# A WKV and feed-forward kernel: two combinations read PSUM, row statistics two rows at once, norms on GpSimd, weights as a strided view

### What does this kernel compute?

```python
x = x + wkv(time_decay, time_first, k=layernorm(x), v=ctx)
h = einsum('bsd,fd->bsf', layernorm(x), W1)          # F = 1024
q = clip(round(h / 0.1), -32768, 32767)
a = gelu(q * 0.1)
x = x + einsum('bsf,df->bsd', a, W2)
# wkv, for each channel: w = -exp(time_decay), u = time_first
#   y_t = (past_num + exp(u + k_t) * v_t) / (past_den + exp(u + k_t))
#   past = exp(w) * past + exp(k_t) * (v_t, 1)
```

### What does the change do?

- The groups are of 2, 4, 4, 4 and 2 sequences.
- The combination of state and own term reads the own term from the PSUM banks. The scaled copy on ScalarE is gone; the scale of time_first is moved into exp(-u) for the past and into the logarithm's scale and the exponential's bias. The logarithm and the exponential run on each half of the channels.
- Row statistics: one instruction takes two rows with their elements interleaved, and its statistics of the even and of the odd elements are those of the two rows. The aggregation is gone, and GpSimd makes variance, negated mean, inverse root and shift from them.
- The second norm's normalisation runs on GpSimd.
- ScalarE writes both the fp16 high part and the f32 form of z from PSUM, by halves, and VectorE makes the low part from PSUM. GpSimd's pass for the high part is gone.
- The bf16 weights are the upper 16-bit words of the f32 weights, read with a stride; the two rounding passes are gone.
- All four looks at the weights run on ScalarE. `numden` has two buffers. In each program the attention work is placed at other values of f, listed here with the core of the diff.

```diff
-    AT = dict(last_v=3, turn_y=0, turn_z=5, turn_second=1, turn_first=5,
-              add_attention=0, normalise=3, z_low=7, combine_first=2, scan_second=0, combine_second=3,
-              newton=6, divide=7, scan_first=5,
-              scale_first=0, scale_second=2, guess=4, copy_z=4,
-              root=3, product=6, z_high=6)
+    AT = dict(scan_first=0, attention=1, scan_second=2, add_ffn=5, z_low=5, newton=6, divide=7,
+              norm=2, product=5, last_v=7,
+              guess=3, copy_z=4,
+              turn_y=0, turn_second=1, turn_z=4, turn_first=6)
...
-    SIZES = (3, 4, 4, 3, 2)
+    SIZES = (2, 4, 4, 4, 2)
...
+        def z_bank(g, h):
+            return ps_yz[:, h * GT:h * GT + SIZES[g] * T]
+        def z_half(tile, g, h):
+            gt = SIZES[g] * T
+            return tile[g % 2][:, h * gt:(h + 1) * gt]
...
+        def high_words(weights):
+            return weights.bitcast(BF16).rearrange("p (n e) -> p n e", e=2)[:, :, 1]
...
-            def root1(g):
-                pool.wait_ge(var1_ready, g + 1)
-                PL.tensor_tensor(rstd1[:, batches(g)], ve1[:, batches(g)], minus_half[:, 0:SIZES[g]],
-                                 ALU.pow).then_inc(rstd1_ready, 1)
+            def moments_of(k, g, st):
+                b = batches(g)
+                PL.tensor_scalar(ve[:, k, b], st[:, b, 2], 1.0 / C, EPS, ALU.mult, ALU.add).then_inc(moments[k], 1)
+                PL.tensor_scalar(nmean[:, k, b], st[:, b, 1], -1.0, 1.0, ALU.mult, ALU.mult).then_inc(moments[k], 1)
+                pool.wait_ge(moments[k], 2 * (g + 1))
+                PL.tensor_tensor(rstd[:, k, b], ve[:, k, b], minus_half[:, 0:SIZES[g]],
+                                 ALU.pow).then_inc(rooted[k], 1)
+                pool.wait_ge(rooted[k], g + 1)
+            def norm1(g):
+                b = batches(g)
+                pool.wait_ge(stats1, g + 1)
+                moments_of(0, g, st1)
+                PL.tensor_tensor(nmr1[:, b], nmean[:, 0, b], rstd[:, 0, b], ALU.mult).then_inc(nmr1_ready, 1)
             def times_v(g):
                 b = batches(g)
                 pool.wait_ge(e_ready, g + 1)
                 pool.wait_ge(v_in[g], 16)
                 PL.tensor_tensor(ev_nat[:, b, :], e_nat[:, b, :], ev_nat[:, b, :], ALU.mult).then_inc(ev_ready, 1)
-            def root2(g):
-                pool.wait_ge(var2_ready, g + 1)
-                PL.tensor_tensor(rstd2[:, batches(g)], ve2[:, batches(g)], minus_half[:, 0:SIZES[g]],
-                                 ALU.pow).then_inc(rstd2_ready, 1)
-            def round_weights(k):
-                full, rounded = ((w1T, w1Tb), (w2T, w2Tb))[k]
-                pool.wait_ge(w_copied, 4 * (k + 1))
-                PL.tensor_scalar(rounded[:], full[:], 1.0, 1.0, ALU.mult, ALU.mult).then_inc(w_rounded, 1)
-            def z_high(g):
-                pool.wait_ge(zT_ready, g + 1)
-                if g >= 2:
-                    pool.wait_ge(h_ready, FT * (g - 1))
-                PL.tensor_scalar(pair(zT_hi[g % 2], g), pair(zT[g % 2], g), 1.0, 1.0,
-                                 ALU.mult, ALU.mult).then_inc(zT_hi_ready, 1)
+            def norm2(g):
+                pool.wait_ge(stats2, g + 1)
+                moments_of(1, g, st2)
+                if g >= 1:
+                    pool.wait_ge(z_turned, g)
+                for i in range(SIZES[g]):
+                    b = STARTS[g] + i
+                    last = PL.tensor_scalar(z[:, i, :], xs[:, b, :], nmean[:, 1, b:b + 1], rstd[:, 1, b:b + 1],
+                                            ALU.add, ALU.mult)
+                last.then_inc(z_ready, 1)
...
-            root1(0)
+            norm1(0)
             times_v(0)
-            root1(1)
+            norm1(1)
             times_v(1)
             newton_product(0)
-            root1(2)
-            root1(3)
-            round_weights(0)
-            root1(4)
+            norm1(2)
+            norm2(0)
+            norm1(3)
             times_v(2)
-            root2(0)
             newton_product(1)
-            z_high(0)
-            round_weights(1)
+            norm1(4)
             times_v(3)
...
-                    if f == AT["root"] and g + 1 < G:
-                        root2(g + 1)
                     at = pair_at(g, f, HIGH_LAG)
-                    if at and at[1] in POOL_HIGH:
+                    if at:
                         high_part(*at)
+                    if f == AT["norm"] and g + 1 < G:
+                        norm2(g + 1)
                     if f == AT["product"] and g + 2 < G:
                         newton_product(g + 2)
...
-            def scaled_copy(g, h):
-                a.wait_ge(scanned, CH * g + h + 1)
-                if g == 0 and h == 0:
-                    a.wait_ge(coeffs_ready, 3)
-                if g >= 1:
-                    a.wait_ge(numden_ready, CH * (g - 1) + h + 1)
-                S.activation(pair(ee[h], g), pair(wkv_banks(g, h), g), ACT.Copy,
-                             scale=eu[:, h:h + 1]).then_inc(ee_ready, 1)
             def reciprocal_guess(g):
-                a.wait_ge(numden_ready, CH * (g + 1))
+                a.wait_ge(coeffs_ready, 3)
                 if g >= 1:
                     a.wait_ge(newton_ready, g)
-                S.activation(halves(rden, g), dens(g), ACT.Ln).then_inc(log_ready, 1)
-                a.wait_ge(log_ready, g + 1)
-                S.activation(pair(rden, g), pair(rden, g), ACT.Exp, scale=-1.0).then_inc(rden_ready, 1)
+                for h in range(CH):
+                    a.wait_ge(numden_ready, CH * g + h + 1)
+                    S.activation(halves(rden, g)[:, h], dens(g)[:, h], ACT.Ln,
+                                 scale=shrink[:, h:h + 1]).then_inc(log_ready, 1)
+                for h in range(CH):
+                    a.wait_ge(log_ready, CH * g + h + 1)
+                    last = S.activation(halves(rden, g)[:, h], halves(rden, g)[:, h], ACT.Exp, scale=-1.0,
+                                        bias=par_t[:, 2, h:h + 1])
+                last.then_inc(rden_ready, 1)
...
             def look_at_weights(k):
                 words, arrived = weight_words(k)
                 a.wait_ge(arrived, 16)
-                S.activation(act_lo[:, k].bitcast(U16), words, ACT.Copy,
+                if k >= 2:
+                    a.wait_ge(bits_ready, k - 1)
+                S.activation(look[:, k % 2], words, ACT.Copy,
                              accum_out=low_bits[:, k:k + 1]).then_inc(bits_ready, 1)
...
-                S.activation(pair(zT[g % 2], g), pair(ps_yz, g), ACT.Copy,
-                             scale=Z_SCALE).then_inc(zT_ready, 1)
+                for h in range(CH):
+                    S.activation(z_half(zT_hi, g, h), z_bank(g, h), ACT.Copy, scale=Z_SCALE)
+                    S.activation(z_half(zT, g, h), z_bank(g, h), ACT.Copy, scale=Z_SCALE).then_inc(zT_ready, 1)
...
-            def statistics(g, source_ready, source_count, st, mv, ve, stats, aggr, var_ready):
-                v.wait_ge(source_ready, source_count)
-                for b in range(STARTS[g], STARTS[g] + SIZES[g]):
-                    last = V.bn_stats(st[:, b, :], xs[:, b, :])
-                last.then_inc(stats, 1)
-                v.wait_ge(stats, g + 1)
-                for b in range(STARTS[g], STARTS[g] + SIZES[g]):
-                    last = V.bn_aggr(mv[:, b, :], st[:, b, :])
-                last.then_inc(aggr, 1)
-                v.wait_ge(aggr, g + 1)
-                V.tensor_scalar(ve[:, batches(g)], mv[:, batches(g), 1], EPS, None,
-                                ALU.add).then_inc(var_ready, 1)
+            def statistics(g, st, done):
+                for b in range(STARTS[g], STARTS[g] + SIZES[g], 2):
+                    last = V.bn_stats(st[:, b:b + 2, :].rearrange("p b k -> p (b k)"),
+                                      xs[:, b:b + 2, :].rearrange("p b c -> p c b"))
+                last.then_inc(done, 1)
...
-            def shift1(g):
-                b = batches(g)
-                v.wait_ge(rstd1_ready, g + 1)
-                V.scalar_tensor_tensor(out=nmr1[:, b], in0=mv1[:, b, 0], scalar=-1.0, in1=rstd1[:, b],
-                                       op0=ALU.mult, op1=ALU.mult).then_inc(nmr1_ready, 1)
...
-            def look_at_weights(k):
-                words, arrived = weight_words(k)
-                v.wait_ge(arrived, 16)
-                V.tensor_reduce(low_bits[:, k:k + 1], words, AX_X, ALU.max).then_inc(bits_ready, 1)
...
-                v.wait_ge(ee_ready, CH * g + h + 1)
-                past, own = pair(state[h], g), pair(ee[h], g)
-                to = pair(numden[:, h], g)
-                past, own, to = (x.rearrange("p (n t) -> p n t", t=T) for x in (past, own, to))
-                V.scalar_tensor_tensor(out=to[:, :, 1:T], in0=past[:, :, 0:T - 1], scalar=em[:, h:h + 1],
+                before_, own, to = pair(state[h], g), pair(wkv_banks(g, h), g), pair(numden[g % 2][:, h], g)
```

(99 more changed lines are left out.)

143 lines of the change are left out of this document (44 added, 99 removed).

### What did one profiled run look like?

The page is one execution under the profiler, slowest core; times in us unless marked ns, Lnnn a source line. Parts: engine busy times, 40 slices in busy tenths (PEclk is TensorE's granted clock), DMA queues, the critical chain, the costliest instruction groups (busy, mean ns, idle before and its releaser), DMA issues.

```text
span 141.4 us, 1702 instructions
## 1 busy us (share of the span) xinstructions
PE 91.5 (65%) x578; PEld 68.4 (48%) x578; DVE 115.9 (82%) x181; ACT 83.6 (59%) x125; POOL 67.1 (47%) x57
## 2 busy tenths in 40 slices
PE   0009521932631696297299695759996989999870
PEld 0009411932530463195067363537664677688660
DVE  0457999999968999969979999997999998644622
ACT  3037555856992163969434769940799946566520
POOL 5253616595599307309911435840733766442310
PEclk9999996586555559959959999987999999999999
DMA  4899990000000000000000002000002200030202
GB/s 111 219 364 387 354 336 10 2 0 0 0 5 5 0 5 0 2 0 0 0 0 0 0 5 96 15 0 0 0 5 78 75 0 0 27 126 0 95 16 74
DMA packets 8250, 8.52 MB, mean 60 GB/s; under 512 B 816, under 2 KB 7984, under 8 KB 8240
## 3 DMA queue, kind: packets, MB, share of 16 engines
q1 hardware_dynamic: 8240, 8.39, 18.1%
HBM read 6.29 MB, written 2.10 MB: 59 GB/s over the span
## 4 chain that ended last, share of the span: by engine, by line
DVE 50%; issue 19%; PE 13%; POOL 10%; ACT 3%; DMA 2%; POOLq 1%; DVEq 0%
DVE state L566 9%; DVE numden L577 6%; DVE st L505 6%; DVE act_lo L637 5%; DVE y_neg L594 5%; PE ps_o L813 4%; POOL act_hi L330 4%; PE ps_h L795 3%; DVE zT_lo L618 3%; DVE z L609 3%; PE ps_yz L760 3%; DVE newton L585 3%; DMA xs<-in_x 2%; DVE xs L600 2%; DVE out_sb L646 2%
## 5 line engine op out<-in xcount | busy, mean ns | idle before, releaser
L795 PE MATMUL ps_h<-zT_hi,w1Tb 128*128 128x384 f16 (+2 forms) x80 | 27.8, 353 | 12.7 <-DVE zT_lo L618 10.0
L439 ACT ACTIVATE hq<-ps_h 128x384 int16<-128x384 f32 (+2 forms) x40 | 20.0, 508 | 25.5 <-PE ps_h L795 25.3
L813 PE MATMUL ps_o<-w2Tb,act_hi 128*128 128x256 bf16 x128 | 30.8, 279 | 5.8 <-DVE out_sb L646 3.8
L330 POOL TENSOR_SCALAR act_hi<-act 128x768 f16<-128x768 f32 (+2 forms) x20 | 23.3, 1163 | 17.3 <-ACT act L448 16.8
L813 PE MATMUL ps_o<-w2Tb,act_lo 128*128 128x256 bf16 x128 | 30.6, 277 | 0.0
L795 PE MATMUL ps_h<-zT_lo,w1Tb 128*128 128x384 f16 (+2 forms) x80 | 27.8, 353 | 0.0
L637 DVE SCALAR_TENSOR_TENSOR act_lo<-act,act_hi 128x768 f16<-128x768 f32 (+2 forms) x20 | 22.6, 1131 | 5.4 <-POOL act_hi L330 5.4
L735 PE MATMUL ps_wkv<-ident,ev_nat 128*128 128x128 f32 x29 | 6.9, 369 | 22.6 <-POOL ev_nat L302 12.0
L448 ACT ACTIVATE act<-hq 128x768 f32<-128x768 int16 (+2 forms) x20 | 17.7, 886 | 0.6
L566 DVE TENSOR_TENSOR_SCAN state<-decay_row,ps_wkv 128x1024 f32<-128x1024 f32 (+2 forms) x9 | 16.8, 1865 | 1.5 <-PE ps_wkv L735 1.5
L813 PEld LDWEIGHTS ps_o<-w2Tb,act_hi 128*128 128x128 f16 x128 | 12.8, 100 | 10.5 <-DVE out_sb L646 4.8
(11 more groups left out here) (68 smaller groups left out, 161.6 us busy)
## 6 DMA issues: line engine op xcount, KB each, us to landing
w_nat<-in_L_ffn_W SPq DMA_DIRECT2D x2, 1024.0 KB, 10.1
xs<-in_x SPq DMA_DIRECT2D x2, 512.0 KB, 7.8
ev_nat<-in_ctx SPq DMA_DIRECT2D x2, 512.0 KB, 8.7
out_dram<-out_sb SPq DMA_DIRECT2D x2, 512.0 KB, 4.1
xs<-in_x SPq DMA_DIRECT2D x2, 384.0 KB, 6.7
ev_nat<-in_ctx SPq DMA_DIRECT2D x2, 384.0 KB, 6.7
out_dram<-out_sb SPq DMA_DIRECT2D x2, 384.0 KB, 2.5
xs<-in_x SPq DMA_DIRECT2D x1, 256.0 KB, 8.2
```

Of the source, the lines that this page charges most:

```text
L330: PL.tensor_scalar(pair(act_hi[:, m % A_BUF], g), pair(act[:, m % A_BUF], g), A_SCALE, 1.0, ALU.mult, ALU.mult).then_inc(hi_by_pool, 1)
L439: S.activation(hq[:, m % Q_BUF, n % 2 * gt:(n % 2 + 1) * gt], ps_h[:, n % 2, 0:gt], ACT.Identity, scale=1.0 / (Q_SCALE * Z_SCALE)).then_in ...
L795: last = PE.matmul(ps_h[:, n % 2, 0:gt], weights[:, h, f * P:(f + 1) * P], part[g % 2][:, h * gt:(h + 1) * gt], start=(k == 0), stop=(k == ...
L813: last = PE.matmul(ps_o[:, i, :], part[:, m % A_BUF, n % 2 * gt + i * T:n % 2 * gt + (i + 1) * T], weights[:, f, :], start=(f == 0 and i % ...
```

### How fast was the old version?

| of before | us |
|---|---|
| median of 3 runs | 143.17 (142.21 to 143.34) |
| span of the profiled execution | 141.4 |
| TensorE matmul busy | 91.5 |
| VectorE busy | 115.9 |
| ScalarE busy | 83.6 |
| GpSimd busy | 67.1 |
| VectorE: variance plus epsilon (L512) | 3.1 |
| VectorE: shift of the first norm (L525) | 0.8 |
| VectorE: two looks at the weights' low bits (L547) | 2.4 |
| ScalarE: scaled copies of the turned exp(k) and its product with v (L399) | 9.5 |
| GpSimd: high part of z (L321) | 6.7 |
| GpSimd: rounding of both weights to bf16 (L314) | 3.8 |

### What was predicted before the run?

The prediction took VectorE to bound the kernel until the last group; of 20 us off it, the loop returns 6 to 7 and the prologue 9 to 10, so 143 - 16 = 127 us, 118 to 137 in 8 of 10 cases.

### Did it help?

New time over old: 1.0403, so slower.

| | median us | against the kernel before, same chip |
|---|---|---|
| before | 142.69 (141.39 to 143.34, 4 runs) | |
| changed | 148.58 (147.41 to 150.57, 4 runs) | 1.0403, 95% interval 1.0328 to 1.0478 |

The change makes the kernel 4% slower, some 5.8 us. The profiled execution of the changed kernel is its slowest, with a span of 148.7 us where others had 145.5 to 147.6, and that of the kernel before is also above its median, so the two traces differ by 7.3 us and the times by 5.8.

The account below looks back on a forecast made before the run.

Parts of the forecast that it names:

- VectorE bounds the kernel, and nearly all of its work lies on the path, half of it in the prologue.: Until the last group: 20 us off VectorE, nearly all on the path, about half in the prologue and half in the loop.
- the terms of that sum: VectorE work removed: 17.0 us of dropped instructions, some 2.5 of z's low part, at most 1 of statistics; together 20 us.
- The loop returns 6 to 7 of its 10 us.: Feed-forward loop: about half of VectorE's 20 us saving lies there, but only 6 to 7 us would come off the time.
- TensorE becomes the next limit.: In the loop: TensorE, busy 15.77 to 19.29 of 21 us, limits next, so the loop returns only 6 to 7 us.
- A first group of two also shortens each step.: Prologue: a first group of two shortens each step, within a prologue gain of 9 to 10 us; no size of its own.
- GpSimd has room for 7 to 8 us of normalisation.: GpSimd gives up 10.5 us of high part and rounding, takes about 7 to 8 us of normalisation plus small operations.
- The low part of z loses a third by reading PSUM.: VectorE's low part of z, 1,944 ns per group of four, loses a third with one PSUM operand, some 2.5 us in all.
- The rival, strided weights at half rate: TensorE's 256 projections take up to twice as long, 36 us more, ending near 153 us; chance of over 1% slower 0.10.

### Why was the prediction wrong?

The forecast was 127 us, 16 us less, and the kernel takes 148.6.

- **Main cause of the loss: the order of VectorE's prologue.** The prologue is all that runs before the first matmul of the feed-forward loop. The change put the verdict on the weights, on which TensorE's branch into the loop waits, behind the second group's Newton step, division and low part of z, and it put the first group's addition of the attention behind a scan that waits for TensorE. Undoing the first alone took the kernel from 1.040 to 1.019 of the time before; undoing both gave 1.005 (0.998 to 1.012), with all else of the change in place. The old group sizes on top gave 0.989. So the 4.0% are made up of 3.5 for the order, 1.6 for the sizes and 1.1 gained by the rest. The forecast never looked at the order; it treated the prologue as a sum of busy times and took 9 to 10 us off it. The loop started 3.6 us later instead.
- **"VectorE bounds the kernel, and nearly all of its work lies on the path, half of it in the prologue."** This is the step that failed. The work did go, 23.6 us of it against 20 forecast (7.8 before the loop and 15.7 in it), and the terms of that sum were right: statistics 1.0 us off, low part of z 2.6 off, five kinds of instruction gone, and 2.6 off the combinations, which the forecast had not counted. But VectorE's busy share of nearly 1 in the prologue did not mean that each microsecond of it was a microsecond of the end. Much of it filled waits on a chain that goes round all engines (scan, combination, logarithm, product on GpSimd, Newton step, quotient, transposes, addition, norm, transposes, copies). With the old sizes and the order mended, 5.8 us of VectorE's work were gone ahead of the loop (35.8 to 30.0), the start of the loop did not move (45.5 to 45.4 us), and the time fell by 1.1% (ratio 0.989, 0.980 to 0.999), some 1.5 us of the 16. From the other side, with the second norm's normalisation moved back to VectorE, 6.8 us of work, the kernel took 1.039 against 1.040, though GpSimd lost 8.7 us by the same edit.
- **"The loop returns 6 to 7 of its 10 us."** Here the idea was sound and its size was not reached. In the first group's stage VectorE did set the pace: with the new sizes in both, the stage fell from 25.1 us in the kernel before (VectorE busy for 23.06) to 17.6 in the changed one (9.59). But the stages behind it grew, the second from 23.6 to 25.8 us, the others by 0.3 to 1.0. With the new sizes in both kernels the loop fell from 99.8 to 96.3 us (95.1 with the order mended), with the old ones from 92.5 to 89.0. The new placement took part of it: with the scan and combination of the first half of the channels moved ahead, much as the kernel before has them, the second group's stage fell from 25.8 to 20.8 us and the loop was 7.0 us shorter than in the kernel before with the same sizes. Of these 5.0 us about 1 us reached the time of that run, as its first stage was 1.6 us longer and its start 0.9 us later.
- **"TensorE becomes the next limit."** Not in the second group's stage: TensorE is busy for 17.94 of 25.84 us, and a granted clock of 0.87 instead of 0.93 left the stage as long. In the third and fourth it is near it: the third took 1.1 us more at a clock of 0.93 than at 1.00, and in the fourth TensorE is busy for 15.42 of 16.16 us.
- **"A first group of two also shortens each step."** Half right and outweighed. Taken alone into the kernel before, the new sizes started the loop 2.8 us sooner and made it 7.3 us longer, for 1.035 (1.026 to 1.044) of the time. The first stage did not shrink with its group, as it is set by the attention of the next two; the fourth, which TensorE sets, grew by 2.1 us. In the changed kernel they lengthen the loop alike (95.1 against 89.0 us with the order mended), but its late prologue scaled with the first group and hid it: with the old sizes back it took 1.039. Only with the order mended do they show, as 142.9 against 140.2 us.
- **"GpSimd has room for 7 to 8 us of normalisation."** It had, but the row behind the figure gives less: 1,515 ns for 1,024 columns come to 6.1 us for 4,096, and the sixteen instructions took 8.7 (554 ns each), so the size came near by luck. The small operations, which the forecast left without a size, cost 592 ns for each variance, where VectorE had needed 169 in eight of ten and 828 in the other two. No run takes them off GpSimd. They are on the path to the start: between z of the first group and the next product of exp(k) and v, variance, mean, root and shift of one group take 1.8 us.
- **"The low part of z loses a third by reading PSUM."** The size is right (two halves of 692 ns for 1,944), the reason is another. For 128x512 elements the instruction took 691 ns in the kernel before, with both operands in SBUF, and 692 ns with one in PSUM. What was slow before was its company: the three that started while GpSimd had an instruction under way took 2.63, 1.84 and 2.05 us, and the two that started beside an idle GpSimd 0.94 and 0.69. With one operand in PSUM, in the changed kernel, it takes 0.69 us also in the middle of a GpSimd product (63.80 us of its trace, in a product from 63.30 to 65.66).
- **The rival, strided weights at half rate, did not come.** The groups of TensorE in the changed kernel, against means of 279 and 277 ns for the same matmuls before:

```profile
L690 PE MATMUL ps_o<-w2T,act_hi 128*128 128x256 bf16 x128 | 32.2, 284 | 5.1 <-DVE out_sb L551 2.7
...
L690 PE MATMUL ps_o<-w2T,act_lo 128*128 128x256 bf16 x128 | 31.9, 282 | 0.0
```

The weights' upper words, read with a stride of 4 bytes, cost at most 5 ns each. In the last two stages, where the clock was full in both kernels, the means are 276 and 274 ns against 273 and 273. The Trainium skill, "SBUF — State Buffer", section "Door 1: The DMA port swizzle", says that consecutive accesses to one 16-byte line run at full bandwidth and that it takes two of them to a line; by that rule a stride of 4 bytes, with four to a line, is free, and the trace agrees.

What stays open: which of the loop's waits sets the stage of the second group when the scan is out of the way, and what the kernel would take with the old sizes, the old order and the scan ahead together, which was not run.

### What carries over to other kernels?

When engines with fixed programs meet in semaphores, a busy share of 95% is not yet a bound: an instruction taken off the full engine is worth only what the chain behind it gets sooner. In the first stage here 9.5 us of work off VectorE made the stage 5.9 us shorter (same sizes, same place of the scan); in the prologue 5.8 us off left the start where it was; so the worth is to be asked stage by stage, and the place in the order counts beside the sum. Before moving work, mark in the trace what releases the first instruction of the main loop and of each stage, and check that the new order keeps everything ahead of it that was ahead; a verdict that steers a branch belongs as early as its inputs allow. Group sizes are to be chosen by which engine sets each stage: take work from the stage that the group's own work sets, not from one that the neighbours' work sets.

### What did the runs show of the hardware?

A branch on a value costs TensorE some 4 us from the verdict to the first matmul, where its operands were ready before: 45.1 to 49.1 us in the changed kernel, 44.2 to 48.1 with the norm on VectorE, 45.6 to 50.0 with the scan ahead. The DMA view of the changed kernel, 44 to 50 us, in 40 slices:

```profile
DMA  0000000000000000030000000000000000000040
GB/s 0 0 0 0 0 0 0 0 0 0 0 0 0 0 0 0 0 109 0 0 0 0 0 0 0 0 0 0 0 0 0 0 0 0 0 0 0 0 109 0
...
q8 instruction: 2, 0.03, 2.1%
```

A packet of instructions of 0.02 MB is fetched in the 18th slice, at about 46.6 us, 1.5 us after the verdict, and the other kernels show one at the same distance. The Trainium skill, "Runtime: NRT & Kernel Launch", section "Instruction fetch mechanics", says that a taken branch out of the prefetched window has to wait for its target to be fetched; the packet fits that, though no row tells for which engine it was fetched, nor how much of the 4 us it is.

Even GpSimd's smallest instructions take as long as a large one of VectorE beside them. Timeline of both in the changed kernel, 41 to 45 us:

```profile
41.72 1.23 DVE L514 SCALAR_TENSOR_TENSOR newton<-newton,rden 128x1024 f32<-128x1024 f32 x1 [7.32 <-POOL newton L312]
41.77 1.23 POOL L270 TENSOR_SCALAR ve<-st 128x2 f32<-128x2 f32 x1
42.98 1.22 DVE L522 TENSOR_TENSOR y_neg<-numden,newton 128x1024 f32<-128x1024 f32 x1
43.07 1.18 POOL L271 TENSOR_SCALAR nmean<-st 128x2 f32<-128x2 f32 x1
```

The two GpSimd instructions of 128x2 elements, 0.19 us each at 32.7 and 33.0 us of the same trace, took 1.23 and 1.18 us here, each ending within 0.05 us of the VectorE instruction that had started just ahead of it. The other way round, the same y_neg instruction took 2.17 us at 67.8 us, beside a product on GpSimd. The Trainium skill, "SBUF — State Buffer", section "Who interferes with whom", says that a VectorE instruction with two inputs in SBUF contends with a GpSimd instruction that reads SBUF, and the trace agrees.
